# Bias products between transposes, three bridge steps, and loads issued ahead of stores in a graph layer

### Which function is being tuned?

```python
h = jnp.maximum(_layernorm(x, axis=-1), 0.0)
seg = dst * r + edge_type
sums = jax.ops.segment_sum(h[src], seg, num_segments=n * r)
cnt = jax.ops.segment_sum(jnp.ones_like(src, dtype=h.dtype), seg, num_segments=n * r)
mean = (sums / jnp.maximum(cnt, 1.0)[:, None]).reshape(n, r, fin)
out = jnp.einsum('nri,rio->no', mean, W) + h @ W_root + bias
return x + jax.nn.relu(out)
```

### What was edited?

The schedule has three BRIDGE steps where it had one, and two ROOT steps fewer. In every step SyncE issues the next load ahead of the store of the finished step. The bias product (a 128x512 bf16 product for a pair, 128x256 for an edge tile of AGG) was the first product of its job; it is now issued as products of 256 columns, each behind one of the first transposes of the next job, and the wait for the output buffer moves with it.

```diff
-        lengths = [self.BLOCKS // SORT_BLOCKS, 4, self.TILES // EDGE, 1, self.BLOCKS // EDGE]
+        lengths = [self.BLOCKS // SORT_BLOCKS, 4, self.TILES // EDGE, 3, self.BLOCKS // EDGE]
...
+                if st.turn is not None or st.base + UNROLL < STEPS:
+
+                    sp.dma_start(flat(xin[u]), node_rows(x, st.after(UNROLL))).then_inc(x_in[u], 16)
                 sp.dma_start(node_rows(out, st), flat(xout[u % 2])).then_inc(x_out[u], 16)
-                if st.turn is not None or st.base + UNROLL < STEPS:
-
-                    sp.dma_start(flat(xin[u]), node_rows(x, st.after(UNROLL))).then_inc(x_in[u], 16)
...
-            def turn(st, j):
+            def biased_in(st, j):
+
+                return 2 if j[1] is not None else 1 if st.kind == AGG else 0
+
+            def add_bias(st, j, t):
+
                 pos, pair, edge, v = j
+                if t == 0:
+                    wait(pe, fin, st.job(pos, 1 - SLOTS))
+                MM(psO[v][:, t, :], (ones3 if edge is None else ones3_agg)[:, :], bias_rows[:, :],
+                   start=(t == 0), stop=False, skip_group_check=True)
+
+            def turn(st, j, owner=None, due=None):
+                pos, pair, edge, v = j
+                parts = biased_in(owner, due) if due else 0
...
-                ins.then_inc(turned, 1)
+                        if t * KC + k == (KC if pair is None else 2 * KC) - 1:
+                            ins.then_inc(turned, 1)
+                        if t * KC + k < parts:
+                            add_bias(owner, due, t * KC + k)
...
-                wait(pe, fin, st.job(pos, 1 - SLOTS))
+                if st.kind == MSG and edge is not None:
+                    wait(pe, fin, st.job(pos, 1 - SLOTS))
                 if pair is not None:
-                    MM(psO[v][:, :, :], ones3[:, :], bias_rows[:, :].rearrange("p (a f) -> p a f", a=1).broadcast_to([P, 2, F]),
-                       start=True, stop=False, skip_group_check=True)
...
-                    MM(psO[v][:, 0, :], ones3_agg[:, :], bias_rows[:, :], start=True, stop=False)
...
-                    turn(st, a)
+                    turn(st, a, st, b)
                     product(st, b, types)
```

More of the change, by code:

```diff
@@ L402, in body @@
                     relay(st.after(-1))
-                sp.dma_start(node_rows(out, st), flat(xout[u % 2])).then_inc(x_out[u], 16)
                 if st.turn is not None or st.base + UNROLL < STEPS:
                     sp.dma_start(flat(xin[u]), node_rows(x, st.after(UNROLL))).then_inc(x_in[u], 16)
+                sp.dma_start(node_rows(out, st), flat(xout[u % 2])).then_inc(x_out[u], 16)
                 if st.kind == MSG:
@@ L1055, in product @@
                         for k in range(KC):
-                            MM(psO[v][:, 0, :], left[v % len(left)][:, k, :], right[:, k, :], start=False, stop=False)
+                            MM(psO[v][:, 0, :], left[v % len(left)][:, k, :], right[:, k, :], start=False, stop=False,
+                               skip_group_check=True)
                     if edge == 0:
@@ L1060, in product @@
                     pe.wait_ge(carry, st.nth(EDGE, edge + 1))
-                    ins = MM(psO[v][:, 0, :], smat[u % 2][:, edge, :], mbuf[u][:, edge, :], start=False, stop=True)
+                    ins = MM(psO[v][:, 0, :], smat[u % 2][:, edge, :], mbuf[u][:, edge, :], start=False, stop=True,
+                             skip_group_check=True)
                 ins.then_inc(prods, 1)
@@ L1065, in body @@
                 jobs = st.jobs()
-                turn(st, jobs[0])
                 if st.base:
                     prev = st.after(-1)
+                    turn(st, jobs[0], prev, prev.jobs()[-1])
                     product(prev, prev.jobs()[-1], {})
+                else:
+                    turn(st, jobs[0])
                 types = types_of(st) if st.kind == MSG else {}
@@ L1087, in _ @@
             last = Step(pl, STEPS - 1)
+            for t in range(2):
+                add_bias(last, last.jobs()[-1], t)
             product(last, last.jobs()[-1], {})
```

### What did one profiled run look like?

One profiled execution on the slowest core, in us unless ns is written; L12 is line 12 of the kernel. 1 busy time (PEld: TensorE's weight loads), 2 busy tenths in 40 slices (PEclk: granted clock), 3 DMA queues, 4 the chain that ended last, 5 costly groups with the idle time before them and its releaser, 6 DMA issues.

```text
span 814.8 us, 18808 instructions
## 1 busy us (share of the span) xinstructions
PE 737.1 (90%) x5191; PEld 684.3 (84%) x5192; DVE 667.0 (82%) x1536; ACT 545.4 (67%) x1203; POOL 462.7 (57%) x540
## 2 busy tenths in 40 slices
PE   0499998899999999999599999999999998889991
PEld 0399997789999999998499999999999988888991
DVE  4899978988888888888488888888888778789980
ACT  0334444678878888787388788888888776667760
POOL 5596715243444444424677777777777777762221
PEclk9999999999999999999799999999999999999996
DMA  5123436577777777887677777777777689897751
GB/s 193 37 102 106 149 111 224 167 243 246 245 259 227 253 254 235 259 210 242 217 234 236 237 232 233 233 236 239 239 239 239 213 280 298 291 306 255 259 213 72
DMA packets 68463, 178.53 MB, mean 219 GB/s; under 512 B 10589, under 2 KB 27128, under 8 KB 68406
## 3 DMA queue, kind: packets, MB, share of 16 engines
q1 hardware_dynamic: 48870, 126.05, 46.4%
q0 software_dynamic: 19536, 51.79, 20.3%
HBM read 100.82 MB, written 78.56 MB: 220 GB/s over the span
## 4 chain that ended last, share of the span: by engine, by line
PE 73%; DVE 10%; DMA 10%; issue 3%; SPq 2%; ACT 1%; DVEq 0%; POOL 0%; POOLq 0%; ACTq 0%
PE psO L1042 25%; PE psT L1004 13%; PE psO L1046 11%; PE psO L1056 9%; DMA xin<-in_x_dram 8%; PE psO L1061 5%; PE psR L961 5%; PE psO L1027 4%; DVE raw L637 3%; DVE hT_b L843 2%; DVE xout L861 2%; PE psO L1050 1%; DMA smat<-dsts 1%; SPq L403 1%; SPq L365 1%
## 5 line engine op out<-in xcount | busy, mean ns | idle before, releaser
L483 POOL DMA_INDIRECT xg<-in_x_dram,gidx x208 | 197.6, 950 | 196.1 <-DVE xout L861 117.9
L553 ACT ACTIVATE h<-xin,nmean,rstd 128x256 f32<-128x256 f32 x392 | 212.3, 590 | 45.1 <-DVE nmean L648 43.3
L1004 PE MATMUL psT<-ident,h 128*128 128x128 f32 x1200 | 198.9, 274 | 3.0 <-ACT h L553 2.2
L1004 PEld LDWEIGHTS psT<-ident,h 128*128 128x128 f32 x1200 | 150.9, 142 | 27.1 <-ACT h L553 2.8
L563 ACT ACTIVATE hT_a<-psT 128x512 fp32r<-128x512 f32 (+1 forms) x268 | 136.6, 510 | 47.4 <-PE psT L1004 43.0
L861 DVE SCALAR_TENSOR_TENSOR xout<-psO,xin 128x512 f32<-128x512 f32 x196 | 134.2, 685 | 33.0 <-PE psO L1042 31.7
L843 DVE TENSOR_TENSOR hT_b<-psT,hT_a 128x512 fp32r<-128x512 f32 (+1 forms) x268 | 155.2, 579 | 4.2 <-ACT hT_a L563 3.2
L637 DVE BATCH_NORM_STATS2 raw<-xin 128x6 f32<-128x512 f32 x196 | 132.8, 697 | 22.6 <-DMA xin<-in_x_dram 22.6
L523 POOL DMA_INDIRECT out_dram<-orow,oidx x99 | 97.9, 989 | 80.1 <-SPq L394 44.3
L1042 PE MATMUL psO<-wr_a,hT_a 128*128 128x256 f32 x672 | 138.7, 328 | 0.0
L548 ACT ACTIVATE h<-xg,nmean,rstd 128x256 f32<-128x256 f32 x208 | 122.8, 590 | 4.4 <-DVE nmean L648 4.4
(11 more groups left out here) (184 smaller groups left out, 965.8 us busy)
## 6 DMA issues: line engine op xcount, KB each, us to landing
xin<-in_x_dram SPq DMA_DIRECT2D x98, 512.0 KB, 4.9
out_dram<-xout SPq DMA_DIRECT2D x98, 512.0 KB
msgs<-mbuf SPq DMA_DIRECT2D x27, 512.0 KB, 6.0
smat<-dsts SPq DMA_DIRECT2D x25, 256.0 KB, 4.5
xg<-in_x_dram,gidx POOLq DMA_INDIRECT x208, 4.6
w_sb<-in_L_gnn_W_dram SPq DMA_DIRECT2D x2, 1024.0 KB, 10.0
mbuf<-msgs,midx POOLq DMA_INDIRECT x100
out_dram<-orow,oidx POOLq DMA_INDIRECT x99
```

Of the source, the lines that this page charges most:

```text
L483: nc.gpsimd.indirect_dma_start(out=xg[st.slot][:, k, :], out_offset=None, in_=x[:, :], in_offset=bass.IndirectOffsetOnAxis(ap=gidx[:, c:c ...
L553: ins = nc.scalar.activation(h[v][:, c, :], xin[u][:, t, :], ACT.Relu, scale=rstd[u][:, t:t + 1], bias=nmean[u][:, t:t + 1])
L1004: ins = nc.tensor.transpose(psT[v % 2][:, t * KC + k, :], h[v][:, t, k * P:(k + 1) * P], ident[:, :])
```

### How fast was the old version?

| | before |
|---|---|
| median of 3 runs | 815.92 us (813.75 to 820.8) |
| the profiled execution | 816.56 us, span 814.8 us |
| TensorE products busy | 737.1 us (90%) |
| VectorE busy | 667.0 us (82%) |
| ScalarE busy | 545.4 us (67%) |
| GpSimd busy | 462.7 us (57%) |
| mean DMA rate | 219 GB/s |
| granted TensorE clock, 450 to 620 us | 1.00 |
| granted TensorE clock, 396 to 404 us | 0.50 |
| TensorE busy, 450 to 620 us | 170.00 of 170.00 us |
| TensorE busy, 620 to 780 us | 147.62 of 160.00 us |

### Did it help?

Change in run time: +2.2%.

The change makes the kernel slower: 834.24 us (833.04 to 836.98) beside 815.25 us (813.75 to 820.8), a ratio of 1.0225 with a 95% interval of 1.017 to 1.0279. The profiled spans are 832.5 and 814.8 us, 17.7 us apart. TensorE is busy for 740.8 us where it was 737.1, so the time is not in its work.

A forecast was written before the change was run, and what follows sets the result against it. TensorE was taken to bound the kernel's middle, with node loads pacing the closing root stage. The terms 815.9 + 24 - 10.5 - 6 - 2 gave about 821 us, range 804 to 832.

The forecast's parts named there:

- the bridge: Ahead of aggregation: row gathers queued behind sixteen message gathers stall VectorE in the third bridge step; first edge product 24 us later.
- The two root steps fewer: Closing root stage: two steps fewer pay back 10.45 us, the distance of two load waits two steps apart.
- loads issued first: Root stage: issuing loads ahead of stores shortens the load loop, where a load takes 5.63 us; counted as 6 us gained.
- the later store: Loads issued first: stores land later and only two output buffers exist; a caution beside the 6 us gain.
- The bias: Bias product and transposes on TensorE: same columns, both streaming already; interleaving gains perhaps 2 us where TensorE would have waited.
- The opposite case of the forecast: Root steps bound by products, weight loads hidden between transposes: 15 us from loads, 12 us from bias, about 802 us.

### Why was the prediction right about the bridge and wrong in its sum?

The prediction was 821 us, with a range of 804 to 832; 834.24 us was measured where the kernel before took 815.25.

**The main cause, and it was predicted.** The forecast was that three bridge steps do not fill the gap ahead of aggregation but put a longer one there. They move the row gathers of the second aggregation step into a place where VectorE needs them two steps ahead, behind sixteen message gathers that GpSimd issues in one run. In the profile VectorE waits 19.67 us for these rows inside the third bridge step, TensorE 18.37 us for VectorE. Three bridge steps alone made 832.96 us out of 818.06, most of the measured loss; with those gathers issued ahead of the message gathers the whole change took 813.25 us. The forecast let TensorE resume with the first edge job near 424, 24 us later than before, at 399.72; the same product of that job started at 424.88. The step as a whole ended 22.35 us later: from its first message product to its second result TensorE needed 6.6 us before (400.31 to 406.94) and 4.2 us after (425.12 to 429.29). The granted clock was 0.50, the lower of its two levels, from 396 to 404 us before; after, it was 0.54 from 421 to 424 us, and part of the slow stretch fell on the bridge step instead.

**The two root steps fewer.** Forecast as 10.45 us back. With three bridge steps alone the root stage gained 10.86 us (149.65 - 138.79). Right.

**The step that failed: loads issued first.** The forecast counted a gain of 6 us, because the load in the root loop would shorten. With the load ahead of the store and nothing else, the kernel took 821.71 us beside 818.06, a loss of 0.43% (0.22% to 0.64%). Two things were wrong. The root stage gained nothing, 149.77 us beside 149.65: the load began about half a microsecond sooner but ended on average 5.9 us after its buffer was free (10 loops of the chain of waits), where the kernel before shows 5.7 (12 loops). Issued sooner, it landed no sooner. In the whole change the root stage was 1.3 us shorter than with three bridge steps alone (137.48 beside 138.79), which is the most that can be credited to it there. The Trainium skill, in "DMA: Bandwidth & Descriptors", section "Two DMAs through the same engine are not ordered", says that descriptors of one queue start in order but are pipelined, with reads and writes in queues apart. The trace agrees as far as it can: a store issued first did not delay the load by its own length, since from issue to landing the load took 5.3 us behind the store and 5.7 us ahead of it (medians of the same loops).

The other thing was not in the sum at all: the transfer that is issued behind both. In the aggregation stage SyncE loads the destination rows of a later step behind the load and the store; with the load first they landed after 5.3 us instead of 4.5 and VectorE waited 7.5 us for them where it had waited for none. Each of the 24 steps became 0.34 us longer, 8.2 us in all in the profile of this edit alone, which was one of its longer executions (824.33 us), and 7.5 us in that of the whole change. The parts do not add up in this stage: three bridge steps alone added 2.2 us to it and the bias halves alone 2.1. But the three profiled kernels with the load first take 10.32 to 10.35 us a step, and the three with the store first 10.01 to 10.11. The forecast had named the later store as a danger, but only for the two output buffers; it did not ask what else stands in that queue. Why those rows land later was not isolated: the bytes ahead of them are the same. What the profiles of that stage show is that the transfer issued second took longer: a store landed 5.5 us after its issue with the load first alone, and 2.9 us with three bridge steps alone, where it goes first.

In the profile the sum of the forecast, 5.5 us more, is 12.2 us short of the 17.7 us found: 7.5 us from the aggregation steps, 4.3 us from the root stage (16.45 us forecast, 12.17 found), 2.0 us from the bias, less 1.65 us by which the bridge cost less than the 24 us. By the medians of the parts run alone the same step stands out: three bridge steps cost 14.9 us (13.5 forecast with the two root steps taken off), the bias halves gained 1.1 us, not clear of noise (2 forecast), and the load order cost 3.65 us where 6 were to be gained.

**The bias.** Forecast as 2 us won, the columns being the same. The halves alone gave a ratio of 0.9987 (0.9964 to 1.001), no difference that can be measured. Transposes and halves each hold TensorE for 0.11 us whatever their order, 2.09 us for a job where it was 2.06. The opposite case of the forecast, 802 us by weight loads hidden between transposes, asked for a gap between transposes that was not there: before, four of them took 0.43 to 0.44 us.

### What carries over to other kernels?

Before adding steps to fill a gap, follow each transfer that the later stage needs to the place in program order where it is issued: here a queue that runs strictly in order put twenty gathers, 25 us of issue, between a need that had moved forward by two steps and its data. When two transfers trade places in a queue, look at the third one behind them, and at which stage has no slack for it, before counting what the first one wins.

### What did the runs show of the hardware?

A gather of 128 rows of 1 KB costs GpSimd 0.95 us and another 0.30 us before the next can start, in these traces, so four of a step take 5 us even where the DMA engines are busy for less than half the time: from 400 to 408 us of the kernel before their share was 0.32 to 0.41 while gathers were issued at this pace. Now and then the pause is longer, 1.88 us behind the first message gather of the kernel after; the traces do not show why. A bias product of 256 columns in bf16 and a transpose of 128 columns in float32 took the same time on TensorE, 0.11 us at the full clock and 0.21 us where the granted clock was 0.50: the time of both went with the clock. They followed each other without a gap, so nothing was hidden between them.
